# Second attention: turning the head halves with partition shuffles instead of a matrix product

## The edit

The matrix `turn` and its three products a round are gone. For queries, VectorE shuffles partitions (the two halves of every head change places, within groups of 32 partitions) from Qb to a new buffer Qs, and multiplies that with sines that carry the sign. For keys, GpSimd first multiplies Kb with signed sines into a new buffer Ks, and VectorE shuffles the product into KT. GpSimd's list is put in another order, and TensorE's waits for the turned operands become waits for the evacuated ones.

```diff
--- before.py
+++ after.py
@@ -1748,7 +1748,8 @@
 
 
     X, mask_all = res["X"], res["mask_all"]
-    ident, turn = con["ident"], con["turn"]
+    ident = con["ident"]
+    turn = [c + HD1 // 2 if c % HD1 < HD1 // 2 else c - HD1 // 2 for c in range(32)]
     cos, sin, causal = con["cos"], con["sin"], con["causal"]
     cos_q = con["cos_q"].rearrange("p (o s) -> p o s", o=2)
     sin_q = con["sin_q"].rearrange("p (o s) -> p o s", o=2)
@@ -1808,9 +1809,11 @@
         xT = sb("xT", [P, DC, S])
         Kb = sb("Kb", [P, DC, SC])
         Kc = sb("Kc", [P, DC, SC])
+        Ks = sb("Ks", [P, DC, SC])
         KT = sb("KT", [P, 2, DC, SC])
         Qb = sb("Qb", [P, DC, S])
         Qc = sb("Qc", [P, 2, DC, S])
+        Qs = sb("Qs", [P, DC, S])
         QT = sb("QT", [P, 2, 2, DC, S])
         pad = sb("pad", [P, DC, SP1 - SC])
         V = sb("V", [KC1, 2, 2 * VW])
@@ -1841,7 +1844,6 @@
         logits_ps = tail_ps[:S, 480:480 + E]
         xT_ps = front[0][:, 0:DC * S].rearrange("p (j s) -> p j s", j=DC)
         q_ps = front[0][:, 0:DC * S]
-        q_turn_ps = front[0][:, DC * S:2 * DC * S]
 
         pool_tally = res["pool_tally"]
         dve_tally = res["dve_tally"]
@@ -1865,8 +1867,7 @@
         k_done = sem("k_done")
         q_done = sem("q_done")
         v_done = sem("v_done")
-        k_turned = sem("k_turned")
-        q_turned = sem("q_turned")
+        Ks_ready = sem("Ks_ready")
         Kb_ready = sem("Kb_ready")
         Qb_ready = sem("Qb_ready")
         Kc_ready = sem("Kc_ready")
@@ -1986,6 +1987,10 @@
                     pool.wait_ge(Kb_ready, DC * b + m + 1)
                     nc.gpsimd.tensor_tensor(out=Kc[:, m, :], in0=Kb[:, m, :], in1=cos, op=ALU.mult).then_inc(Kc_ready, 1)
 
+                def k_sin(b, m):
+                    pool.wait_ge(Kb_ready, DC * b + m + 1)
+                    nc.gpsimd.tensor_tensor(out=Ks[:, m, :], in0=Kb[:, m, :], in1=sin, op=ALU.mult).then_inc(Ks_ready, 1)
+
                 def k_add(b, turn_of, m):
                     pool.wait_ge(Kc_ready, DC * b + m + 1)
                     pool.wait_ge(k_turn_read, DC * b + m + 1)
@@ -2001,12 +2006,14 @@
                         gather(g)
                     if is_within(f):
                         q_cos(f)
+                        k_sin(f, 0)
                         k_cos(f, 0)
                         q_add(f, other)
+                        k_sin(f, 1)
+                        k_add(f, other, 0)
                     if is_within(g):
                         x_rstd(g)
                     if is_within(f):
-                        k_add(f, other, 0)
                         k_cos(f, 1)
                     if is_at_least(b, 1):
                         t_scale(t)
@@ -2020,10 +2027,14 @@
                 nc.gpsimd.memset(V[:, :, :], 0.0).then_inc(set_up, 1)
                 pool.wait_ge(set_up, 3)
                 pool.wait_ge(weights_in, 16 * N_WEIGHTS)
-                for b in range(2):
-                    gather(b)
-                    x_rstd(b)
-                    add_bo(b)
+                gather(0)
+                x_rstd(0)
+                add_bo(0)
+                gather(1)
+                k_sin(0, 0)
+                k_sin(0, 1)
+                x_rstd(1)
+                add_bo(1)
                 q_cos(0)
                 k_cos(0, 0)
                 q_add(0, 0)
@@ -2158,14 +2169,10 @@
                             last = mm(q_ps[:, m * S:(m + 1) * S], wq[:, c, m * P:(m + 1) * P], xT[:, c, :], start=(c == 0), stop=(c == 1))
                     last.then_inc(q_done, 1)
 
-                def turn_queries(b):
-                    pe.wait_ge(Qb_ready, DC * (b + 1))
-                    mm(q_turn_ps, turn, Qb[:, :, :].rearrange("p m s -> p (m s)"), start=True, stop=True).then_inc(q_turned, 1)
-
                 def keys(b, m):
                     pe.wait_ge(c_split, DC * (b + 1))
                     if m == 1:
-                        pe.wait_ge(q_turn_read, b + 1)
+                        pe.wait_ge(Qb_ready, DC * (b + 1))
                     ms = slice(m * P, (m + 1) * P)
                     terms = [t for c in range(DC) for t in
                              three_terms(wk_h[:, c, ms], wk_l[:, c, ms], ctxT_h[:, c, 0:SC1], ctxT_l[:, c, 0:SC1])]
@@ -2173,13 +2180,9 @@
                         last = mm(front[1 - m][:, 0:SC1], w, x, start=(n == 0), stop=(n == len(terms) - 1))
                     last.then_inc(k_done, 1)
 
-                def turn_keys(b, m):
-                    pe.wait_ge(Kb_ready, DC * b + m + 1)
-                    mm(front[1 - m][:, 0:SC], turn, Kb[:, m, :], start=True, stop=True).then_inc(k_turned, 1)
-
                 def values(b, j):
                     if j < 2:
-                        pe.wait_ge(k_turn_read, DC * b + j + 1)
+                        pe.wait_ge(Kb_ready, DC * b + j + 1)
                     else:
                         pe.wait_ge(V_ready, NC1 * b + 1)
                     js = slice(j * KC1, (j + 1) * KC1)
@@ -2198,12 +2201,8 @@
                         c_transposes(b, 1)
                     if s == 2:
                         keys(b, 0)
-                        turn_queries(b)
                     if s == 3:
-                        turn_keys(b, 0)
                         keys(b, 1)
-                    if s == 4:
-                        turn_keys(b, 1)
                     if s == 5:
                         values(b, 0)
                         values(b, 1)
@@ -2347,13 +2346,15 @@
                     v.drain()
 
                 def q_turn(b, turn_of):
-                    dve.wait_ge(q_turned, b + 1)
-                    v.tensor_tensor(QT[:, turn_of, :, :, :], q_turn_ps.rearrange("p (m s) -> p m s", m=DC)[:, None, :, :].broadcast_to([P, 2, DC, S]),
+                    wait_apart(dve, Qb_ready, DC * (b + 1), dve_tally)
+                    v.stream_shuffle(Qs[:, :, :], Qb[:, :, :], turn)
+                    v.drain()
+                    v.tensor_tensor(QT[:, turn_of, :, :, :], Qs[:, None, :, :].broadcast_to([P, 2, DC, S]),
                                     sin_q[:, :, None, :].broadcast_to([P, 2, DC, S]), ALU.mult).then_inc(q_turn_read, 1)
 
                 def k_turn(b, turn_of, m):
-                    dve.wait_ge(k_turned, DC * b + m + 1)
-                    v.tensor_tensor(KT[:, turn_of, m, :], front[1 - m][:, 0:SC], sin, ALU.mult).then_inc(k_turn_read, 1)
+                    wait_apart(dve, Ks_ready, DC * b + m + 1, dve_tally)
+                    v.stream_shuffle(KT[:, turn_of, m, :], Ks[:, m, :], turn).then_inc(k_turn_read, 1)
 
                 def v_evacuate(b, turn_of, j):
                     halves = V[:, turn_of, :].rearrange("p (o x) -> p o x", o=2)[:, :, j * D:(j + 1) * D]
@@ -2491,7 +2492,7 @@
                 keep_logits(B - 1)
 
 
-PACK = [("tri", S), ("ones", S), ("iota8", E), ("row_no", 1), ("cos", SC), ("sin", SC), ("causal", SC), ("cos_q", 2 * S), ("sin_q", 2 * S), ("turn", P)]
+PACK = [("tri", S), ("ones", S), ("iota8", E), ("row_no", 1), ("cos", SC), ("sin", SC), ("causal", SC), ("cos_q", 2 * S), ("sin_q", 2 * S)]
 PACK_W = sum(n for _, n in PACK)
 BITS = 30
 ROUTE = [("blocks", P), ("tri_blocks", P), ("place", RUN), ("bits", BITS // 2 * 3), ("token", B), ("eighth", E), ("slot_no", NT), ("pick", 2 * E)]
@@ -2514,15 +2515,11 @@
     t["causal"] = np.where(np.arange(SC)[None, :] > p, NEG_INF, 0.0)
     half_of = np.where(np.arange(2)[None, :, None] == (p[:, :, None] // HD1) % 2, -1.0 / np.sqrt(HD1), 0.0)
     t["cos_q"] = (half_of * t["cos"][:, None, 0:S]).reshape(P, 2 * S)
-    t["sin_q"] = (half_of * t["sin"][:, None, 0:S]).reshape(P, 2 * S)
-
-    turn = np.zeros((P, P))
-    for c in range(P):
-        if c % HD1 < HD1 // 2:
-            turn[c + HD1 // 2, c] = -1.0
-        else:
-            turn[c - HD1 // 2, c] = 1.0
-    t["turn"] = turn
+
+
+    second = np.where(p % HD1 < HD1 // 2, 1.0, -1.0)
+    t["sin_q"] = (-second[:, :, None] * half_of * t["sin"][:, None, 0:S]).reshape(P, 2 * S)
+    t["sin"] = second * t["sin"]
 
 
     q = np.arange(P)[None, :]
```

## What the kernel has to compute

```python
x1, x2 = jnp.split(x, 2, axis=-1)          # the two halves (8 channels each) of a head
rot = jnp.concatenate([-x2, x1], axis=-1)
return x * cos + rot * sin
...
scores = jnp.einsum('bqhd,bkhd->bhqk', q, k) / np.sqrt(D) + mask
attn = jax.nn.softmax(scores, axis=-1)
out = jnp.einsum('bhqk,bkhd->bqhd', attn, v).reshape(b, ql, E)
return out @ wo.T + bo
```

## The kernel as it stood

| what | value |
|---|---|
| time, median of 3 runs | 2655.36 us (2654.96 to 2658.22) |
| the profiled execution: time, span | 2653.2 us, 2651.4 us |
| second attention, first to last turn of queries | 1173.4 to 1929.4 us |
| busy in 1400 to 1500 us: TensorE, VectorE, ScalarE, GpSimd | 100.00, 69.10, 72.94, 34.86 us |
| granted TensorE clock in that stretch | 1.00 |
| ScalarE's wait for the transposed probabilities, 1400 to 1600 us | 43.8 us |
| start of the second key sine product on VectorE, two rounds | 1499.80 and 1524.00 us |

### Its profile

One profiled execution on the slowest core, in us unless ns is written; L12 is line 12 of the kernel. 1 busy time (PEld: TensorE's weight loads), 2 busy tenths in 40 slices (PEclk: granted clock), 3 DMA queues, 4 the chain that ended last, 5 costly groups with the idle time before them and its releaser, 6 DMA issues. The chain is left out here.

```text
span 2651.4 us, 58913 instructions
## 1 busy us (share of the span) xinstructions
PE 2462.6 (93%) x19256; PEld 1916.8 (72%) x19256; DVE 1634.6 (62%) x4923; ACT 1321.2 (50%) x3330; POOL 713.8 (27%) x785
## 2 busy tenths in 40 slices
PE   5999999999999969969999999999972999999998
PEld 4777777777777759957777777777751788878887
DVE  4666666666666545536666666666746566666653
ACT  3555555555555535526777777777741233323331
POOL 0121121121121142023333333333310243334442
PEclk9999999999999969979999999999975999999999
DMA  5100100000000024410100010010010233323321
GB/s 151 64 16 20 46 16 20 14 17 19 14 21 14 6 79 136 139 32 26 32 24 29 29 31 24 28 31 29 24 63 5 75 78 73 76 77 80 80 31 18
DMA packets 115130, 118.25 MB, mean 45 GB/s; under 512 B 32660, under 2 KB 104188, under 8 KB 114940
## 3 DMA queue, kind: packets, MB, share of 16 engines
q1 hardware_dynamic: 76128, 93.87, 11.4%
q0 software_dynamic: 38912, 23.18, 4.7%
HBM read 90.58 MB, written 26.21 MB: 44 GB/s over the span
## 5 line engine op out<-in xcount | busy, mean ns | idle before, releaser
L2369 DVE CUSTOM_DVE_ANT_0 a_prob<-a_scores,a_mask 100x361 f32<-100x361 f32 x512 | 251.6, 528 | 92.3 <-PE a_scores L2257 74.0
L2093 ACT ACTIVATE a_prob<-a_prob,a_low 100x361 f32<-100x361 f32 x512 | 301.0, 589 | 10.4 <-DVE a_low L2369 10.4
L2273 PEld LDWEIGHTS a_pt<-ident,a_prob 100*121 100x121 f32 x1536 | 186.3, 187 | 139.3 <-issue 95.9
L2109 ACT ACTIVATE a_PT<-a_pt 121x600 f32<-121x600 f32 x256 | 172.0, 672 | 176.4 <-PE a_pt L2273 172.8
L1372 POOL DMA_INDIRECT out_x<-e_y,e_token_of x64 | 136.2, 2128 | 354.8 <-ACT e_y L1536 337.9
L2273 PE MATMUL a_pt<-ident,a_prob 100*121 100x100 f32 x1536 | 230.1, 286 | 1.4 <-ACT a_PT L2109 1.3
L2257 PE MATMUL a_scores<-a_KT,a_QT 32*100 32x361 f32 x1024 | 221.8, 511 | 5.5 <-POOL a_KT L1992 4.8
L423 ACT ACTIVATE a_prob<-a_prob,a_low 100x461 f32<-100x461 f32 x256 | 173.7, 679 | 95.0 <-DVE a_low L755 95.0
L1522 ACT ACTIVATE e_sg<-e_gate 128x500 f32<-128x500 f32 x128 | 75.4, 589 | 285.8 <-PE e_up L1453 268.7
L755 DVE CUSTOM_DVE_ANT_0 a_prob<-a_scores,a_mask 100x461 f32<-100x461 f32 x256 | 153.2, 637 | 103.6 <-PE a_scores L606 95.8
L1715 DVE TENSOR_TENSOR e_sg<-e_sg,e_up 128x500 f32<-128x500 f32 x128 | 86.3, 674 | 186.3 <-ACT e_sg L1522 185.9
(11 more groups left out here) (310 smaller groups left out, 6732.3 us busy)
## 6 DMA issues: line engine op xcount, KB each, us to landing
a_ctx_in<-in_ctx SPq DMA_DIRECT2D x64, 256.0 KB, 2.7
raw_up<-in_W SPq DMA_DIRECT2D x8, 1024.0 KB, 10.1
raw_down<-in_W SPq DMA_DIRECT2D x8, 1024.0 KB, 5.4
raw_up<-in_pre SPq DMA_DIRECT2D x8, 1024.0 KB, 5.0
raw_gate<-in_gate SPq DMA_DIRECT2D x8, 1024.0 KB, 8.1
raw_down<-in_post SPq DMA_DIRECT2D x8, 1024.0 KB, 12.2
a_ctx_in<-in_ctx SPq DMA_DIRECT2D x64, 105.0 KB, 2.4
disp<-zero SPq DMA_DIRECT2D x2, 2000.0 KB
```

The costliest lines, as they stand in the source:

```text
L2093: nc.scalar.activation(prob[:, k % 8, 0:SC], prob[:, k % 8, 0:SC], ACT.Exp, bias=low[:, k % 8:k % 8 + 1], scale=-1.0, accum_out=rsum[:, tu ...
L2109: nc.scalar.activation(PT[:, PT_SLOT[s], :, :], pt_ps[:KC1, :, 0:NC1 * S], ACT.Copy).then_inc(PT_ready, 1)
L2273: last = nc.tensor.transpose(pt_ps[:KC1, r, c * S:(c + 1) * S], prob[:, k % 8, c * KC1:(c + 1) * KC1], ident[:S, :S])
L2369: v.tensor_tensor_reduce(out=prob[:, k % 8, 0:SC], in0=scores_ps[SCORE_BANK[k]][:S, 0:SC], in1=mask[:, turn_of, :], scale=1.0, scalar=FLT_ ...
```

## Expected

TensorE was taken to bound the second attention; three removed products gave 1.5 to 1.7 us a round, 48 to 55 us in all, less a few us for VectorE's minima: 2608 us predicted, between 2598 and 2630 us.

## Measured

Run time went down by 1.7%.

The changed kernel took 2609.84 us (median of 4 runs, 2606.43 to 2617.04) beside 2656.36 us of the kernel before: a ratio of 0.9831, 95% interval 0.9816 to 0.9846, or 46.5 us less. The profiled execution took 2606.43 us with a span of 2604.6 us. The first turn of queries (now a shuffle) starts at 1173.9 us and the last at 1882.7, 708.8 us apart, where the kernel before needed 756.0: the whole difference of the spans (46.8 us) lies in the second attention.

The account below looks back on a forecast made before the run.

Parts of the forecast that it names:

- TensorE bounds the stage: Second attention, 32 rounds of about 24.2 us: TensorE is busy 100.00 of 100 us, VectorE 69.10, ScalarE 72.94, GpSimd 34.86.
- nothing replaces the products there: On TensorE in the second attention: three products with the turn matrix leave every round and no other work takes their place.
- The sum of 1.5 to 1.7 us a round: TensorE's time from each of the three removed products' starts to its next instruction, added up; 48 to 55 us in all.
- The forecast of the first keys: First keys' product on TensorE: 0.36 us to the next start, nearer 0.6 as part is still inside the key product behind.
- The queries, taken as 0.42 us: Queries' product with the turn matrix on TensorE: 0.42 us a round from its start to the next instruction's start.
- The second keys, taken as 0.73 us: Second keys' product with the turn matrix on TensorE: 0.73 us a round from its start to the next instruction's start.
- The few us taken off for VectorE's minima: Third and fourth step: VectorE's minima come closer to the scores that wait for their banks; a few us taken off.
- The shuffle of the queries, estimated as 0.35 us: One more VectorE instruction a round, 128x200, estimated at 0.35 us from the row of 0.53 us for 361 columns.
- GpSimd's share, forecast as 45%: GpSimd gets two products of about 0.89 us a round, lifting it to some 45% of a shorter round.
- The way to a slower kernel: VectorE stands at shuffles for GpSimd's queue; minima and scores about 1 us late per half, about 2671 us; slower: chance 0.06.
- the new place of that sum: GpSimd's first key sum now stands before the wait for the variance, so next round's key sums end well ahead of first scores.

## Looking back

### Why the prediction was right

The main cause of the 46.5 us is TensorE's time in the three products with the sign matrix, one for the queries and two for the keys in each of 32 rounds. By the profile TensorE works without a gap in this stage (100.00 of 100 us busy, before and after), so what leaves its list leaves the time. With the products put back on TensorE in the changed kernel, with nothing reading or awaiting them, the kernel took 2656.74 us, as before the change; with the products left out of the kernel before and all its waits kept, 2606.35 us.

- That TensorE bounds the stage, and that nothing replaces the products there: shown by those two runs.
- The sum of 1.5 to 1.7 us a round, 48 to 55 us in all: the three steps that lost a product became shorter by 0.33, 0.60 and 0.63 us, 1.56 us together, and the round went from 24.20 to 22.72 us, 1.48 us, which in 32 rounds is 47 us. The forecast of the first keys, "nearer 0.6" than the 0.36 us between two starts, was right: the key product behind that turn took 0.43 us to the next start, and 0.25 us without the turn. Two terms were a little too large. The queries, taken as 0.42 us, gave 0.33. The second keys, taken as 0.73 us, gave 0.63: without the product the weighing of the values starts 0.81 us after the start of the transposes, where the product had started 0.71 us after it. The distance to the next start held some time that passes ahead of the next instruction in any case. That the three distances as read, 1.51 us together, lie so near 1.56 is in part luck: one is too small by 0.24 us, two are too large by 0.09 and 0.10; with 0.6 for the first keys the terms add up to 1.75 us, above the 1.7 that the forecast gave.
- The few us taken off for VectorE's minima that come closer to the scores: about 0.08 us a round came back, about 3 us, in steps 5 and 6 (counted from 0) and not in the third and fourth step. In step 5 the minima are the cause: in the changed kernel the last minimum ahead of the scores ended just as they began, and the scores of the step's two heads took 0.92 us. With the products left out and no shuffles that minimum had ended 0.73 us before the scores, they took 0.85 us, and the step lasted 3.03 us as before the change. In step 4 the minima came closer as forecast, and the scores' weight loads waited 0.23 us for one, but the step is 2.76 us long with the shuffles and without them. With every shuffle made twice the loss came in steps 5 and 6 again, and the kernel took 2641.96 us. What costs the 0.02 us of step 6 is not shown.
- The shuffle of the queries, estimated as 0.35 us, took 0.376; those of the keys 0.564 us in place of 0.529; GpSimd's share, forecast as 45%, was 44.65 of 100 us.
- The way to a slower kernel was VectorE standing at its shuffles for GpSimd's sines. That did not happen: VectorE's idle time ahead of the key shuffles was 0.1 us in a stretch of 200 us. A relative of it was close, though, and the prediction did not see it: with GpSimd's first key sum left behind the root that waits for a variance, GpSimd's next root came late, VectorE stood for it and evacuated the values late, and TensorE waited; the kernel took 2631.3 us. The prediction used the new place of that sum only to argue that the keys come in time for the scores; what it protects is the evacuation of the values.

### What to carry to other kernels

Where one engine has no gap in a stage, measure what a product costs there by the step it stands in: the distance from its start to the next start can be too small (0.36 us for 0.60, because the product behind it then took 0.43 us to the next start, for 0.25) or too large (0.73 for 0.63). The length of the same step with the product left out, as a run of that kernel shows it, is the better price. Work moved to engines that are a quarter or more idle is free only as long as their order keeps them from the bound: here the same two sine products and shuffles cost nothing that could be measured in one order of GpSimd's list and 21.5 us in another. After such a change look for the step where the next engine comes last; here it is VectorE in steps 5 and 6, where the second copy of every shuffle, 1.5 us a round by its durations and 1.21 us from start to start, cost 32 us in all.

### What the runs showed of the hardware

- A shuffle within groups of 32 partitions took 0.376 us for 200 columns and 0.564 us for 361, so about 1.2 ns a column (0.188 us for 161 columns) on top of about 0.14 us; the instruction that sets its pattern took 0.014 us. With every shuffle made twice the second copy started 0.28 us (200 columns) and 0.46 to 0.47 us (361) after the first, so in a row a shuffle costs about 0.1 us less than its duration. The Trainium skill, page "VectorE: DVE Perf Modes", in the section "The TRN2 errata — SBUF-src ops pay a fixed extra latency per instruction" gives (N + 151)/0.96 ns for an fp32 sum of two tensors; by that figure an estimate for 361 columns is 0.533 us. The trace has 0.564, so the shuffle is 0.03 us slower than that estimate. This case's fp32 product of 400 columns took 0.575 us, where the formula gives 0.574.
- Two products of one shape on GpSimd (128x361, the evacuated keys with a table) had different durations in the same stretch: 0.822 us with the sines and 0.985 us with the cosines. The table alone does not decide it: the first sine product of a round took 0.82 us in the changed kernel and 1.02 us with every shuffle made twice. No run here tells what does.
